# Side work of the expert attention spread over other slots

## The diff under test

Side work is moved to other batches and slots. The constants that GpSimd sets in batches 1 and 2 are set ahead of batch 0, the sums of absolute weights and the split of the bias b1 as well. The six steps of each ternary matrix, which stood in batches 5 and 7 (one, one and four in slots 0, 1 and 3), stand in batches 2, 3 and 4, four of the twelve in each. The low half of the bias b2 goes from batch 8 to 5. The low half of y is packed in batches 4, 6, 8, 12, 13 and 14 where it was 4, 6, 8, 10, 12 and 14; the choosing steps are shifted by one, and a scatter waits for the packing of its own rows alone. No arithmetic is dropped.

```diff
-    BIAS_BATCH, COUNT_BATCH, SCATTER_BATCH = 4, 11, 12
+    BIAS_BATCH, COUNT_BATCH, SCATTER_BATCH = 1, 11, 12
+    LOW_IN = (4, 6, 8, 12, 13, 14)
...
-            def constants(b, g):
+            def constants():
+
+                nc.gpsimd.memset(rt["b1p"][:, 2 * E * FC:P], 0.0).then_inc(rt["consts_set"], 1)
+                nc.gpsimd.memset(rt["ones"][:, :], 1.0).then_inc(rt["consts_set"], 1)
...
+                nc.gpsimd.memset(rt["b2s"][:, :, :], 0.0).then_inc(rt["consts_set"], 1)
+
+            def unit_rows(b, g):
...
                 if b == 2:
-                    nc.gpsimd.memset(rt["b2s"][:, 2 * g:2 * g + 2, :], 0.0).then_inc(rt["consts_set"], 1)
-                if b == 3:
                     nc.gpsimd.memset(rt["hot"][:, at], 0.0).then_inc(rt["consts_set"], 1)
...
-                    pool.wait_ge(rt["y_packed"], QS)
...
+                    if n % (TOP * Q) == 0:
+                        pool.wait_ge(rt["y_packed"], n // (TOP * Q) + 1)
                     rt_scatter(nc, rt, w, 0, n)
...
             take_v(0, 0)
+            constants()
...
             def routing(b, g):
 
-                if b == 2 and g == 3:
-                    dve.wait_ge(w["D_ready"], W_D)
-                    for j in range(2):
-                        last = nc.vector.tensor_reduce(rt["total"][:, j:j + 1], w[f"D_W{j + 1}"][:, :], AX_X, ALU.add,
-                                                       apply_absolute_value=True)
-                    last.then_inc(rt["total_ready"], 1)
...
-                if b == 5 or b == 7:
-                    for n in {0: (0,), 1: (1,), 3: (2, 3, 4, 5)}.get(g, ()):
-                        make_ternary(nc, dve, rt, w, (b - 5) // 2, n)
-                if b == 8 and g == 3:
+                if 2 <= b < 5:
+                    for n in {0: (0,), 1: (1,), 3: (2, 3)}.get(g, ()):
+                        make_ternary(nc, dve, rt, w, *divmod(4 * (b - 2) + n, 6))
+                if b == 5 and g == 3:
                     dve.wait_ge(rt["bias_step"], 3)
...
-                if g == 3 and turned_in(b - 1) is not None:
-                    rt_low(nc, dve, rt, y_all, turned_in(b - 1))
+                if g == 3 and b in LOW_IN:
+                    rt_low(nc, dve, rt, y_all, LOW_IN.index(b))
                 if b == COUNT_BATCH - 2 and g == 3:
                     dve.wait_ge(rt["consts_set"], ROUTE_SET)
-                    for n in range(5):
+                    for n in range(4):
                         rt_choose(nc, dve, rt, 0, n)
                 if b == COUNT_BATCH - 1:
-                    for n in {0: (5, 6), 1: (7, 8), 3: (9, 10, 11)}.get(g, ()):
+                    for n in {0: (4, 5), 1: (6, 7), 3: (8, 9, 10, 11)}.get(g, ()):
                         rt_choose(nc, dve, rt, 0, n)
...
+            dve.wait_ge(w["D_ready"], W_D)
             x_lo(0)
+            total(0)
...
             qkv_lo(0, 0, 0)
+            total(1)
             qkv_lo(0, 0, 1)
```

More of the change, by code:

```diff
@@ L680, in take_v @@
                     .then_inc(v_ready, 1)
-            def constants(b, g):
-                at = slice(g * PIECE, (g + 1) * PIECE)
[L685 to L699, removed]
@@ new lines, in constants @@
+            def constants():
+                nc.gpsimd.memset(rt["b1p"][:, 2 * E * FC:P], 0.0).then_inc(rt["consts_set"], 1)
+                nc.gpsimd.memset(rt["ones"][:, :], 1.0).then_inc(rt["consts_set"], 1)
+                nc.gpsimd.memset(rt["tri"][:, :], 1.0).then_inc(rt["consts_set"], 1)
+                nc.gpsimd.memset(rt["onesh"][:, :], 1.0).then_inc(rt["consts_set"], 1)
+                nc.gpsimd.memset(rt["run"][:, :, :], 1.0).then_inc(rt["consts_set"], 1)
+                nc.gpsimd.memset(rt["ones8"][:, :], 1.0).then_inc(rt["consts_set"], 1)
+                nc.gpsimd.memset(rt["eight"][:, :], H_SCALE).then_inc(rt["consts_set"], 1)
+                nc.gpsimd.iota(rt["iom8"][:, :, :], pattern=[[1, E], [0, ST]], base=-E, channel_multiplier=0,
+                               allow_small_or_imprecise_dtypes=True).then_inc(rt["consts_set"], 1)
+                nc.gpsimd.iota(rt["iotas"][:, :], pattern=[[1, MOE_SLOTS]], base=0, channel_multiplier=0,
+                               allow_small_or_imprecise_dtypes=True).then_inc(rt["consts_set"], 1)
+                nc.gpsimd.memset(rt["b2s"][:, :, :], 0.0).then_inc(rt["consts_set"], 1)
@@ L745, in batch @@
                             .then_inc(xb_ready, 1)
-                    constants(b, g)
+                    unit_rows(b, g)
                     if b >= SCATTER_BATCH:
@@ L981, in biases @@
                 if b == 2:
-                    act.wait_ge(w["B_ready"], W_B)
-                    nc.scalar.mul(rt["b1p"][:, 0:E * FC], w["B_b1"][:, :], H_SCALE).then_inc(rt["bias_step"], 1)
-                if b == 4:
                     act.wait_ge(rt["b2_loaded"], 2 * 16)
@@ L987, in biases @@
                     nc.scalar.mul(rt["b2s"][0:1, :, 0:D], rt["b2in"][0:1, :].rearrange("p (e d) -> p e d", d=D), W_SCALE)
-                if b == 6:
+                if b == 4:
                     nc.scalar.mul(rt["b2up"][32:33, :], rt["b2in"][32:33, :], W_SCALE).then_inc(rt["bias_step"], 1)
@@ L1014, in _ @@
             x_hi(0)
+            act.wait_ge(w["B_ready"], W_B)
+            nc.scalar.mul(rt["b1p"][:, 0:E * FC], w["B_b1"][:, :], H_SCALE).then_inc(rt["bias_step"], 1)
             qkv_hi(0, 0, 0)
@@ L1138, in batch, with total @@
                             rows_normalise(nc, dve, rt, b - 1)
+            def total(j):
+                last = nc.vector.tensor_reduce(rt["total"][:, j:j + 1], w[f"D_W{j + 1}"][:, :], AX_X, ALU.add,
+                                               apply_absolute_value=True)
+                if j == 1:
+                    last.then_inc(rt["total_ready"], 1)
+            dve.wait_ge(w["D_ready"], W_D)
             x_lo(0)
+            total(0)
+            dve.wait_ge(rt["bias_step"], 1)
+            nc.vector.scalar_tensor_tensor(rt["b1p"][:, E * FC:2 * E * FC], w["B_b1"][:, :], H_SCALE,
+                                           rt["b1p"][:, 0:E * FC], ALU.mult, ALU.subtract).then_inc(rt["bias_step"], 1)
             qkv_lo(0, 0, 0)
+            total(1)
             qkv_lo(0, 0, 1)
@@ L2452 @@
 EO_SCALE = 1.0 / (H_SCALE * W_SCALE)
-B1_PADDED, ONES_SET, B2_ZERO, HOT_FILLED, TABLES_SET, ROUTE_SET = 3, 4, 13, 17, 25, 27
+B1_PADDED, ONES_SET, B2_ZERO, HOT_FILLED, TABLES_SET, ROUTE_SET = 1, 2, 10, 14, 22, 24
 TOTAL_MADE, COUNTED = 2, 3
```

## The computation

```python
# 16 batches of 256 rows of width 128, masked causally; 16 heads of 8
wei = jnp.einsum('bhtf,bhsf->bhts', q, k) * d ** (-0.5)
wei = jax.nn.softmax(jnp.where(mask, wei, -jnp.inf), axis=-1)
attn = jnp.einsum('bhts,bhsf->bhtf', wei, v)
y = x + layernorm(attn, ln1_g, ln1_b)
logits = flat @ gate_W                    # flat is y; 8 experts
topv, topi = jax.lax.top_k(logits, 2)
w = jax.nn.softmax(topv, axis=-1)
# of the second block's feed-forward layer, whose weights are made ternary:
scale = jnp.maximum(jnp.mean(jnp.abs(w)), 1e-08)
w_t = jnp.clip(jnp.round(w / scale), -1.0, 1.0)
h = jnp.einsum('bsd,fd->bsf', x, _ternary(W1)) + b1
out = jnp.einsum('bsf,df->bsd', gelu(h), _ternary(W2)) + b2
```

## Baseline

| What | us |
|---|---|
| median of three runs (lowest, highest) | 1462.44 (1461.96, 1464.74) |
| the profiled execution's own time | 1464.17 |
| its span in the profile | 1462.4 |
| busy over the span: TensorE, VectorE, ScalarE, GpSimd | 1222.8, 1085.3, 848.4, 831.4 |
| VectorE, last slot of batch 5: ternary steps 2, 3, 4, 5 | 0.43, 1.16, 0.69, 0.69 |
| VectorE, last slot of batch 8: low half of the b2 bias, packing of y | 1.22, 1.47 |
| stretch with the second ternary matrix, from 500.52 to 520.13 | 19.61 |
| ordinary stretch with a granted clock of 0.91, from 410.79 to 428.81 | 18.02 |

### One profiled run, no edit

One profiled execution on the slowest core, in us unless ns is written; L12 is line 12 of the kernel. 1 busy time (PEld: TensorE's weight loads), 2 busy tenths in 40 slices (PEclk: granted clock), 3 DMA queues, 4 the chain that ended last, 5 costly groups with the idle time before them and its releaser, 6 DMA issues. The chain is left out here.

```text
span 1462.4 us, 36380 instructions
## 1 busy us (share of the span) xinstructions
PE 1222.8 (84%) x12795; PEld 843.4 (58%) x12795; DVE 1085.3 (74%) x2798; ACT 848.4 (58%) x1809; POOL 831.4 (57%) x938
## 2 busy tenths in 40 slices
PE   5999999984888888878899868888888998898576
PEld 3778777772344444435666535666566666666443
DVE  4888888873677778655546758888989978887367
ACT  5777777752565556542222237766666777776174
POOL 0343343343466334884566518888887878877433
PEclk9999999996898889888899989988989999999788
DMA  6333334335422112212324200232221114112301
GB/s 202 66 71 85 85 87 93 75 58 150 87 44 38 30 26 37 59 44 52 86 83 99 75 21 16 41 60 44 48 44 38 34 35 59 41 32 42 47 15 44
DMA packets 225346, 87.54 MB, mean 60 GB/s; under 512 B 193203, under 2 KB 218548, under 8 KB 225206
## 3 DMA queue, kind: packets, MB, share of 16 engines
q1 hardware_dynamic: 217814, 65.86, 22.7%
q0 software_dynamic: 5824, 14.69, 3.3%
q10 hardware_dynamic: 1568, 5.11, 0.9%
HBM read 18.38 MB, written 16.52 MB: 24 GB/s over the span
## 5 line engine op out<-in xcount | busy, mean ns | idle before, releaser
L1880 POOL TENSOR_SCALAR_AFFINE_SELECT c_sc<-c_sc 128x1024 f16<-128x1024 f16 x128 | 159.1, 1243 | 95.9 <-DVE c_sc L2152 95.0
L217 POOL TENSOR_TENSOR a_onhl<-a_on,a_onhl 128x384 f16<-128x384 f32 (+1 forms) x96 | 90.2, 944 | 210.1 <-ACT a_onhl L392 210.0
L2152 DVE SCALAR_TENSOR_TENSOR c_sc<-c_ps_sc,c_sc 128x384 f16<-128x384 f32 x256 | 130.0, 548 | 44.1 <-ACT c_sc L2086 43.4
L970 ACT ACTIVATE b_probs<-b_ps_st 128x384 f32<-128x384 f32 x256 | 112.0, 491 | 76.7 <-PE b_ps_st L856 72.2
L1990 PE MATMUL c_ps_sc<-c_qT,c_kT 64*128 64x256 f32 x512 | 96.2, 449 | 48.5 <-DVE c_sc L2152 48.1
L1098 DVE TENSOR_REDUCE b_negmax<-b_ps_sc 128x4 f16<-128x512 f32 (+1 forms) x128 | 116.6, 955 | 22.7 <-PE b_ps_sc L835 22.7
L2086 ACT ACTIVATE c_sc<-c_ps_sc 128x384 f16<-128x384 f32 x256 | 112.5, 497 | 34.4 <-PE c_ps_sc L1992 34.0
L1660 ACT ACTIVATE m_hh<-m_ps_h 128x512 f16<-128x512 f32 x78 | 46.6, 597 | 139.3 <-PE m_ps_h L1611 134.2
L670 POOL TENSOR_SCALAR_AFFINE_SELECT b_probs<-b_probs 128x1024 f32<-128x1024 f32 x64 | 72.3, 1130 | 96.6 <-ACT b_probs L970 96.4
L2007 PE MATMUL c_ps_att<-c_vh,c_sc 128*128 128x65 f16 x1536 | 95.5, 197 | 18.7 <-POOL c_sc L1880 18.5
L1863 POOL TENSOR_TENSOR c_oghl<-c_og,c_oghl 128x256 f16<-128x256 f32 x128 | 109.2, 853 | 1.0 <-ACT c_oghl L2094 1.0
(11 more groups left out here) (324 smaller groups left out, 4357.5 us busy)
## 6 DMA issues: line engine op xcount, KB each, us to landing
moe_rows<-fin_xy ACTq DMA_DIRECT2D x2, 2496.0 KB, 11.4
moe_out<-fin_tiles SPq DMA_DIRECT2D x78, 64.0 KB
a_piece<-in_L_ffn_W_dram POOLq DMA_DIRECT2D x8, 512.0 KB, 6.1
a_x_in<-in_L_attn_x_dram SPq DMA_DIRECT2D x16, 128.0 KB, 5.5
out_dram<-d_final SPq DMA_DIRECT2D x8, 256.0 KB, 2.3
b_x_in<-x_all SPq DMA_DIRECT2D x14, 128.0 KB, 2.2
c_x_in<-x_all SPq DMA_DIRECT2D x14, 128.0 KB, 2.5
a_piece<-in_L_attn_w_qkv_dram POOLq DMA_DIRECT2D x3, 512.0 KB, 5.4
```

Of the source, the lines that this page charges most:

```text
L217: nc.gpsimd.tensor_tensor(onhl[:, p, t, 1, m0 * P:m1 * P], on[:, n % 2, 0:(m1 - m0) * P], onhl[:, p, t, 0, m0 * P:m1 * P], ALU.subtract).t ...
L970: nc.scalar.activation(probs[:, g % 2, hh, :], ps_st[hh % 2][:, 0:SC], ACT.Exp, scale=EXP_SCALE)\
L1880: nc.gpsimd.affine_select(out=diag, in_=diag, compare_op=ALU.is_ge, fill=0.0, base=0, pattern=[[0, 4], [0, 2], [1, P]], channel_multiplier ...
L2152: nc.vector.scalar_tensor_tensor(sc[:, (h // 2) % 2, 1, h % 2, :], ps_sc[h % 2][:, 0:SC], SCALE, sc[:, (h // 2) % 2, 0, h % 2, :], ALU.mul ...
```

## Expected

No engine was taken as full; hand-overs between TensorE and VectorE bound the expert attention stage. 8 us saved and about 0.5 us given back, against 1.5 and 2 us charged, net 5 us: 1457.4 us, range 1452 to 1463.

## On the chip

The kernel needs nearly the same time, 0.45% less.

The changed kernel takes 1455.47 us (1450.35 to 1458.82, ten runs) beside 1462.72 us (1456.68 to 1469.26, ten runs) of the kernel before: a ratio of 0.9955 with a 95% interval of 0.9937 to 0.9973, or 6.6 us less with 3.9 to 9.2 us as bounds. Executions of one and the same kernel differ by several microseconds, and TensorE's mean granted clock over the execution differs with them: over 152 timed executions of all the kernels here, each set beside others of its own kernel, one whose mean clock was 0.01 higher took 7.0 us less (uncertainty 0.7 us; correlation -0.87). The profiled executions took 1464.17 us before and 1454.27 us after, at mean clocks of 0.915 and 0.922.

A forecast was written before the change was run, and what follows sets the result against it.

The forecast's parts named there:

- The three stretches: Expert attention batches 5, 7 and 8, holding the long VectorE bursts: 62.4 us forecast to become about 54 once split.
- 1.5 us of delay and 2 us of clock: Batches 2 to 4, taking up the ternary steps: 1.5 us charged directly, 2 us for an extra clock dip.
- 2.1 us of work in that slot: Last slot of batch 4: forecast to hold 2.1 us of VectorE work, where about 1.7 us are free.
- The two steps in batch 2: Ternary steps of 0.43 and 1.16 us on VectorE, forecast to just fill the gap in batch 2.
- The shift of packing and choosing: Moving the fourth group's packing and one choosing step was forecast to give back about 0.5 us.
- the forecast of 5 us: Net gain forecast in the expert attention stage, said to reach the kernel's end in full: 5 us.
- its 8 us for the three bursts: Forecast gain in batches 5, 7 and 8 from splitting their long VectorE bursts: 8 us less.
- Sums and constants ahead of batch 0: Sums moved to the prologue forecast free in VectorE waits of about 2 us; constants in GpSimd's 13.6 us wait.
- the 1.16 us: Time forecast for one ternary step on VectorE, carried along to its new slots in batches 2 and 4.

## Review

### Why the prediction was right in its sum and off in its terms

**The main cause.** VectorE's long stretches of side work in the last slots of batches 5, 7 and 8 held TensorE up: it waited 2.20 us for VectorE's low half of k in batch 5, and 0.62 us there in the changed kernel. With these three bursts put back in the changed kernel, and nothing else undone, its ratio to the kernel before rose from 0.9955 to 1.0016 (0.9992 to 1.0040): the whole gain of 6.6 us was gone. In the profiles those three stretches fell from 62.38 to 49.33 us. The prediction named this cause, forecast 1457.4 us, and 1455.47 us was measured.

**What a burst costs.** Two parts, and the prediction had both. One is delay: the last slot, which I time from the split of x to the low half of q on VectorE, takes 3.62 us with a burst of four ternary steps and 2.03 us without, and a stretch at full clock takes 17.89 us with and 16.31 us without, 1.58 us more. The other is TensorE's clock. While it waits for VectorE, TensorE is busy for 1.87 of 4 us (from 464 us of the kernel before), and its granted clock then falls from 1.00 to 0.50, to 1.2 GHz (the window from 468 us): such stretches took 19.60 to 20.58 us at 0.75 to 0.83 in all six instances without extra matmuls. With 28 idle matmuls put into that wait, both ternary bursts of the kernel before stood at 1.00 and took 17.89 and 17.90 us; with 20 of them one of two did. The Trainium skill, "TensorE: Matmul & The Clock Gate", Part 1, has it that the clock passes all or half of its pulses, that half is the default, and that activity releases it; the 4 us windows at 0.50 and the stretches at 1.00 agree with the two levels, and the stretches that stayed at 1.00 with idle matmuls in the wait agree with the rest.

**How much of the gain was clock.** The delay is read from stretches that stand at the full clock in a profile, with the old order of side work and with the new one. Batches 5, 7 and 8, without their bursts, are shorter by 1.58, 1.49 and 1.04 us, and batch 10 by 0.10 us; batches 0, 3, 4 and 9 are longer by 0.47, 0.11, 1.19 and 0.17 us; the others show no difference that counts. That is 2.3 us of delay less. The measured 6.6 us (3.9 to 9.2) is more than that. With six artificial bursts of 14.4 us of delay the kernel lost 21.6 us (18.2 to 25.0), which also leaves an excess. Delay therefore costs about one and a half times its length here.

The mean granted clocks of the timed executions say where the excess lies. Over 152 of them, each set beside others of its own kernel, an execution whose mean clock is 0.01 higher takes 7.0 us less (uncertainty 0.7 us). The changed kernel stood at 0.9228 and the kernel before at 0.9198, which makes 2 us by this rate (0 to 4); six bursts brought 0.9228 down to 0.9102, which makes 9 us (5 to 12), beside the 7.2 us (3.8 to 10.6) that the delay did not explain. These are estimates, as the rate is a correlation over executions. Idle matmuls in the waits raised the mean clock by 0.0055 (three bursts, kernel before), 0.0093 (three bursts put back), 0.0059 (the new burst of batch 4) and 0.0080 (six bursts), each time by more than its uncertainty, and moved the times by 0.18%, 0.25%, 0.22% and 0.14%, each time faster and none clear of its uncertainty by itself; the four weighted together give roughly 0.18% (0.05 to 0.31). So the clock is a part of what a burst costs in timed runs too. How large that part is in the 6.6 us stays open within these bounds.

**What was wrong in the sum.** The three stretches were put at 17.5 to 18.5 us, as if a short dip of the clock would stay in each. They ran without one, 16.31, 16.41 and 16.61 us: 13.05 us less instead of 8. For batches 2 to 4 the prediction charged 1.5 us of delay and 2 us of clock, and 2.92 us was the outcome: 0.55 us less in batch 2, 0.11 us more in batch 3, and 3.36 us more in batch 4, of which 1.19 us delay and 2.17 us clock by the run that filled the wait behind it. The prediction had read 2.1 us of work in that slot; it was 2.80 us, as one step took 1.43 us for 0.69 us. The two steps in batch 2 did fill the gap and no more: at full clock that stretch took 16.65 us in two runs, and 16.61 us is a stretch of its kind with nothing in it but a packing step. The shift of packing and choosing was to return 0.5 us. The last slots of batches 9 and 10 did become 0.49 us shorter, but the stretch of batch 9 is 17.57 us at full clock with the new order and 17.40 us with the old one, and the two batches together gave nothing back. One term was put at nothing: a copy of b1 and a scaling step on VectorE went from batch 4 to batch 1, ahead of a row maximum, and the stretch that holds them (it starts in the last slot of batch 0) takes 16.79 us at full clock for 16.32 us. That the forecast of 5 us came near the 6.6 us of the medians is in part luck: its 8 us for the three bursts is 5 us too small beside the profiles, and the profiles' difference of 9.84 us is itself above that of the medians.

**What else held.** Sums and constants ahead of batch 0 were free: the slots there take 2.52 us with them and without, and nothing of the gain survived the return of the bursts. GpSimd set its constants between 352.53 and 357.27 us and then still waited 8.95 us.

**Where my idea of the cost fell.** I held that it is the burst, not the delay, that brings the clock down, so that the same work in small pieces would be cheap. Eight added pieces, one in the third slot of each of eight batches, lengthen a stretch by 0.56 us each at full clock (4.5 us), and cost 7.5 us (3.4 to 11.5), as much for each microsecond as the six artificial bursts. Their mean clock was 0.9197, between the changed kernel's 0.9228 and the 0.9162 with the three bursts put back; the executions are too few to tell it from either. The change won because its pieces went into gaps: 1.22 us of bias work in the last slot of batch 5 left that slot at 2.03 us.

### What to carry to other kernels

Side work on an engine that hands work to and fro is free up to the gap it fills, and dear beyond it: price a slot by its gap (here 1.6 us), not the stage by its busy share, and spread work only as far as each piece fits. Where TensorE waits, reckon with a lower clock on top of the delay; one profile catches one pattern of clock dips, so judge changes under 1% by many timed runs with their mean clocks beside them, and use profiles for stretches that stand at the same granted clock.

### What the runs showed that I had not expected

A VectorE pass in the last slot that starts while GpSimd's causal mask runs can be held up until the mask is done. GpSimd, timeline of the kernel before in batch 5:

```profile
462.66 1.15 POOL L670 TENSOR_SCALAR_AFFINE_SELECT b_probs<-b_probs 128x1024 f32<-128x1024 f32 x1 [0.84 <-ACT b_probs L970]
```

The mask ends at 463.81 us, and the step that clips the weights to -1 and 1, from 462.93 us, took 1.16 us and ended at 464.09 us. In the changed kernel this very step stands in slot 1 of batch 4:

```profile
438.45 0.47 DVE L1394 TENSOR_SCALAR m_tern<-m_tern 128x512 f32<-128x512 f32 x1
```

It takes 0.47 us there, and the step that adds the rounding constant, moved to the last slot of batch 3, takes 1.16 us instead of 0.46 us. The prediction had charged the 1.16 us to the step and moved it along; it belongs to the place. About 0.7 us of each burst of 3 us was this. Where the VectorE pass starts first, the mask is the one that lasts longer: 1.57 us in the last slot of batch 4 of the changed kernel, 1.88 us in that of batch 5, beside 1.10 us alone, and the VectorE pass of batch 4 keeps its 0.69 us. The Trainium skill, "GPSIMD Engine Reference", section 1, Specifications, says that GpSimd's interfaces to SBUF are shared with VectorE and that passes in a two-port mode or with two SBUF inputs contend; here a pass with one SBUF input and one with two were held up, by 0.7 us each (1.16 for 0.47 us, and 1.43 for 0.69 us), which agrees; in which mode the first ran no run here shows.
